# Which heads of which far chunks are copied before the maximum is taken, and which are reduced directly

### What does this kernel compute?

```python
scores = jnp.einsum('bhqd,bhkd->bhqk', Q, K) * scale
rel = jnp.clip(jnp.abs(jnp.arange(Mq)[:, None] - jnp.arange(Nk)[None, :]), 0, MAX_REL - 1)
scores = scores + rel_pos_bias[:, rel][None]
attn = jax.nn.softmax(scores, axis=-1)
out = jnp.einsum('bhqk,bhkd->bhqd', attn, V) @ Wo
...
x = x + out
x = x + jnp.tanh(layernorm(x) @ weight @ aux_weight1 @ aux_weight2 + bias)
```

### What does the change do?

Before, of the ten copied far chunks of a group (in order 0 to 9; chunk 12 is always reduced directly) the first four have all four heads copied, and the other six have three copied and one reduced directly. Now the first has all four copied, the second to fourth two copied and two reduced directly, and the other six all four copied. The two halves of a join are one head each where two are copied, else two heads each, and a join comes due with the chunk's last copied head.

```diff
-ALL_COPIED = 4
+HALF_COPIED = (1, 2, 3)
...
 def joined_heads(u, c):
-    return REP if COPIED_CHUNKS[u].index(c) < ALL_COPIED else REP - 1
+    return REP // 2 if COPIED_CHUNKS[u].index(c) in HALF_COPIED else REP
...
     def join(self, dve, u, i, half):
         c, r = PIECES[u][i]
-        if c not in COPIED_CHUNKS[u][1:] or r != REP - 1:
+        if c not in COPIED_CHUNKS[u][1:] or r != joined_heads(u, c) - 1:
             return
-        w, rows = width(c), slice(0, 2) if half == 0 else slice(2, joined_heads(u, c))
+        w, middle = width(c), joined_heads(u, c) // 2
+        rows = slice(0, middle) if half == 0 else slice(middle, 2 * middle)
```

### What did one profiled run look like?

How to read it: one execution, slowest core, us unless ns; L and a number is a source line. 1 busy time by engine, 2 the same in 40 slices (tenths; PEclk the granted TensorE clock), 3 DMA queues, 4 the chain that set the end, 5 groups by cost and what they waited for, 6 DMA issues and landing times.

```text
span 349.3 us, 8545 instructions; the slowest of 8 cores (341.6 to 349.3 us)
## 1 busy us (share of the span) xinstructions
PE 312.9 (90%) x3418; PEld 197.3 (56%) x3418; DVE 282.1 (81%) x412; ACT 227.1 (65%) x400; POOL 224.2 (64%) x198
## 2 busy tenths in 40 slices
PE   0968999999989899999699898979988997999994
PEld 0744655555544656556366555646655665677783
DVE  2668688979899659999949989995998996689753
ACT  4365654456442399987489796749967854667754
POOL 2018797988788546776635486763658675679740
PEclk9998989889899999999999999999999998999999
DMA  6975488999756674493100049320006200000000
GB/s 143 270 187 177 120 222 198 252 269 249 222 178 161 173 180 121 91 282 94 48 20 2 3 100 266 93 57 19 3 2 159 86 2 2 2 3 2 2 4 8
DMA packets 22791, 39.06 MB, mean 112 GB/s; under 512 B 3200, under 2 KB 14336, under 8 KB 22688
## 3 DMA queue, kind: packets, MB, share of 16 engines
q1 hardware_dynamic: 22752, 38.52, 41.4%
HBM read 28.13 MB, written 5.15 MB: 95 GB/s over the span
## 4 chain that ended last, share of the span: by engine, by line
PE 27%; DVE 24%; issue 7%; DMA 4%; ACT 3%; SPq 0%; ACTq 0%; DVEq 0%
DVE best L370 8%; PE banks L1154 6%; PE banks L1159 6%; DVE prob_lo L1304 5%; DMA table_words<-bias_scr 4%; PE banks L1171 4%; PE banks L1173 3%; PE banks L1169 3%; PE banks L309 3%; DVE banks L1297 3%; DVE tops L359 3%; DVE best L381 2%; DVE near_sum L355 1%; ACT prob L1247 1%; ACT seen_words L342 1%
## 5 line engine op out<-in xcount | busy, mean ns | idle before, releaser
L1393 POOL TENSOR_TENSOR prob_lo<-prob 128x512 bf16<-128x512 f32 x121 | 142.2, 1186 | 77.9 <-ACT prob L1247 77.1
L1247 ACT ACTIVATE prob<-banks 128x512 f32<-128x512 f32 x204 | 123.6, 623 | 46.9 <-PE banks L1159 30.1
L1169 PE MATMUL banks<-values,prob 128*128 128x64 f16 x816 | 95.9, 193 | 1.0 <-DVE prob_lo L1304 0.9
L1171 PE MATMUL banks<-values,prob 128*128 128x65 f16 x816 | 96.3, 196 | 0.0
L1173 PE MATMUL banks<-values,prob_lo 128*128 128x65 f16 x816 | 95.6, 193 | 0.0
L1169 PEld LDWEIGHTS banks<-values,prob 128*128 128x128 bf16 x816 | 77.6, 98 | 26.7 <-DVE prob_lo L1304 2.4
L1304 DVE TENSOR_TENSOR prob_lo<-prob 128x512 bf16<-128x512 f32 x83 | 73.6, 890 | 21.8 <-ACT prob L1247 21.7
L1171 PEld LDWEIGHTS banks<-values,prob 128*128 128x128 bf16 x816 | 76.7, 98 | 23.1 <-issue 0.6
L1154 PE MATMUL banks<-q_hihi,k_slot 128*128 128x512 f16 x204 | 77.8, 382 | 0.3 <-PEq L407 0.3
L1159 PE MATMUL banks<-q_low,k_slot 128*128 128x512 f16 x204 | 77.8, 381 | 0.0
L1173 PEld LDWEIGHTS banks<-values,prob_lo 128*128 128x128 bf16 x816 | 77.0, 100 | 0.0
(11 more groups left out here) (135 smaller groups left out, 366.0 us busy)
## 6 DMA issues: line engine op xcount, KB each, us to landing
table_words<-bias_scr SPq DMA_DIRECT2D x16, 512.0 KB, 7.8
tables<-in_cs_k SPq DMA_DIRECT2D x10, 512.0 KB, 6.8
ctxT<-in_ctxT SPq DMA_DIRECT2D x6, 512.0 KB, 9.3
k_scr<-k_slot SPq DMA_DIRECT2D x12, 256.0 KB, 3.9
k_slot<-k_scr SPq DMA_DIRECT2D x24, 128.0 KB, 3.3
k_slot<-k_scr SPq DMA_DIRECT2D x12, 256.0 KB, 4.7
k_slot<-k_slot SPq DMA_DIRECT2D x12, 128.0 KB, 3.1
k_slot<-k_slot SPq DMA_DIRECT2D x24, 64.0 KB, 3.8
```

The source lines that it names most:

```text
L1169: pe.matmul(o_ps[:, r, 0:D], prob_hi[:, n % P_BUFS, rows, 1], values[:, t, u, 0:D], start=(place == 0 and r == 0), stop=False, skip_group_ ...
L1171: pe.matmul(o_ps[:, r, :], prob_hi[:, n % P_BUFS, rows, 1], values[:, t, u, D:VCOLS], start=False, stop=False, skip_group_check=True)
L1247: act.activation(prob[:, n % P_BUFS, :], s_ps[:, n % S_BUFS, :], ACT.Exp, scale=1.0 / SCALE).then_inc(s_exp, 1)
L1393: pool.tensor_tensor(prob_lo[:, n % P_BUFS, :], prob[:, n % P_BUFS, :], prob_hi[:, n % P_BUFS, :, 1], ALU.subtract).then_inc(s_plo, 1)
```

### How long did it take before?

| | us |
|---|---|
| time, median of 2 runs | 350.59 |
| the profiled execution: its own time | 351.1 |
| the profiled execution: span of the slowest core (core 2) | 349.3 |
| TensorE matmul busy | 312.9 (90%) |
| VectorE busy | 282.1 (81%) |
| ScalarE busy | 227.1 (65%) |
| GpSimd busy | 224.2 (64%) |

### Did it help?

New time over old: 1.0307, so slower.

The changed kernel took 362.02 us against 351.23 us for the kernel before in the same comparison: a ratio of 1.0307, 95% interval 1.0285 to 1.0330. It is slower by 10.8 us, and outside the range of the prediction.

What follows compares the result with a forecast made beforehand. TensorE was taken as mostly held up by VectorE and ScalarE, so when each is full counts. Gains of 2.5 us in the first search and 0.5 in each other make 3.5: 350.6 - 3.5 = 347.1 us, between 342.5 and 352.0.

Steps and rivals of the forecast that it cites:

- the totals do not move: Three search stretches: still 30 copies, six direct reductions and the same joins per search, only at other chunks.
- the early work fits into the idle time of the first search: First search: 3.3 us added to VectorE fit into its 4.6 us of idle time; 2.5 us gained in all.
- ScalarE's relief: ScalarE loses six copies of 0.60 us early, 3.6 us, and gets them back later; the first search's chain runs through them.
- the mechanism for the second and third search: VectorE nearly full: of 3.3 us added, 1.6 find room, 1.7 are late; about 2.2 return later, 0.5 gained each.
- a join of half the width: On VectorE, second to fourth chunk: a join over 512 columns counted at 0.890 us, within 1.10 us more per chunk.
- the relief of the later chunks: Six later chunks: 0.55 us less VectorE work each, 3.3 us per search; about 2.2 counted in second and third.
- way to slower: Late 1.7 us delay last bias and table transfer, relief drowns, first search wins nothing: 354.0 us; over 2% slower given 0.05.

Runs made afterwards that it cites:

- late half of the change alone: The changed kernel with all four heads copied in all ten far chunks, so the early ones as before: 351.19 us, ratio 1.0148 to the kernel before.
- early half of the change alone: The changed kernel with the six later far chunks back to three copied and one direct, second to fourth as changed: 354.58 us, ratio 1.0268 to the kernel before.

### Why was the prediction wrong?

The prediction was 347.1 us, 3.5 us faster: the change only moves VectorE's work from the six later far chunks to the second to fourth, and what comes back later outweighs what is late early on. The measured time is 362.0 us against 351.2. Each search has two stretches here: the bias stretch, from the first to the last of the seven near-bias additions of a head group, and the one behind it, from there to VectorE's instruction that writes the bound. Copies are ScalarE's work, joins and direct reductions VectorE's.

**That the totals do not move was right.** VectorE is busy 281.7 us with the change against 282.1 before.

**That the early work fits into the idle time of the first search was wrong, and the profile before showed it.** The prediction counted 3.3 us of added work into the 4.6 us that VectorE was idle in 20 us, and 2.5 us of gain, as ScalarE is relieved. The bias stretch of that search, cut in two just ahead of the first join (kernel before, core 2; the third and fourth columns of times are VectorE and ScalarE):

```profile
121.47:130.84 9.37, 8.78 (x113) 5.13 (x111) 5.70 (x9) 8.14 (x17) 5.05 (x5) 1.00 0.69 167
130.84:141.10 10.26, 10.24 (x139) 6.14 (x138) 10.24 (x13) 10.26 (x21) 7.06 (x7) 1.00 0.38 104
```

All but 0.02 us of the idle time lies ahead of the first join. Behind it, where most of the added work runs, VectorE was busy 10.24 of 10.26 us, and ScalarE all of it. With the change three intervals between near-bias additions took 4.17 us each instead of 2.79, 3.73 and 3.50, one later interval fell from 4.10 to 2.78, and the bias stretch grew by 1.2 us where a gain was counted. ScalarE was relieved, from 18.40 to 14.76 us in that stretch, and waited for VectorE's biases instead, three times 1.61 us. When the added direct reductions were cut to 64 of their 512 columns, the three intervals fell to 3.20 us and the stretch to 18.07 us, 1.56 less than before the change (0.60 less with the late half of the change alone): with that work off VectorE, ScalarE's relief does count. VectorE is not wholly full in the changed stretch: in two of the three intervals it waits 0.45 us for copies.

**The main cause: in the stretch in which the near biases are added VectorE mostly sets the pace, and the change puts direct reductions there.** With that early half of the change alone the kernel's ratio to the one before was 1.0268 (1.0195 to 1.0341); with the whole change it is 1.0307. Over the six stretches (two in each of three searches) the early half alone costs 8.1 us, the late half alone 3.4 and both 11.7. With the early half the bias stretches of the three searches grew by 1.3, 2.3 and 2.6 us; in the second, 1.93 of the 2.34 us are VectorE's added busy time, in the first 0.45 of 1.33. Taking 3.4 us of that work away by cutting the reductions made the changed kernel's second bias stretch 3.0 us shorter, and taking 0.96 us away by cutting the joins made it 0.97 us shorter. Placed behind the biases instead, the same direct reductions cost 3.4 us over the six stretches and not 8.3. The prediction had the mechanism for the second and third search and mis-sized its terms: of 3.3 us of added work it let 1.6 find idle time and 1.7 be late. The added work was 1.93 us in the second search, as a join of half the width took 0.678 us and not the 0.890 that it was counted at, and none of it found room: the stretch grew by 2.34 us. The Trainium skill (Perfetto Trace Analysis, Identifying the Most-Contended Engine) goes by occupancy, the share of time in which an engine executes, to find the engine that limits. The trace agrees in the second search, where it is taken over the stretch concerned (20.35 of 21.86 us), and not in the first, over 20 us that mix a waiting half with a full one.

**The step that the sum failed at most is the relief of the later chunks.** The prediction let 3.3 us less of VectorE's work there come back as 2.5 us in the first search and 2.2 us in each other. On balance nothing came back. With the late half of the change alone, all four heads copied in every far chunk, the kernel was slower too, 1.0148 (1.0106 to 1.0189), though VectorE had less to do: in the second bias stretch 0.83 us less work and 1.27 us more time. A fourth copy is also the last thing that the join waits for. Before, the join began 1.90 us after a bias, behind a direct reduction that VectorE did meanwhile; now it waits for exponential, copy, exponential and fourth copy on ScalarE and begins 2.87 us after the bias, and the next bias stands behind the join. VectorE's waits for copies grew from 1.2 to 8.6 us. With these joins one step later in VectorE's order the waits fell to 2.6 us, and the ratio from 1.0307 to 1.0164 (1.0090 to 1.0237). Behind the last bias the stretches grew by 1.5, 0.5 and 1.1 us, though work was taken from them. In the second and third search VectorE waits for copies there as well; the kernel before and the changed one (core 3, second search):

```profile
DVE best L370 <- ACT seen_words L342: 0.4, 1, 0.4
...
DVE best L371 <- ACT seen_words L342: 3.0, 2, 1.5
```

On the cores where no piece of the bias table came late, VectorE was busy 29.81 of 30.30 us in the second search before and 27.88 of 30.22 with the change, and 29.01 of 29.68 against 27.87 of 30.19 in the third: 1.9 and 1.1 us less work, and no time, or a little more.

The prediction's way to slower (late biases, relief lost, 354.0 us) named two of the three things that happened, but counted no new wait and spared the first search. It let the relief drown in the table transfer. The transfer isn't needed for that: the relief is gone on the cores where the table came in time, too. Late pieces of it went with up to 3.3 us more in a search.

Not settled: why the first search loses 1.5 us behind its last bias. In the bias stretch of the third search the cut of the reductions gave back 1.3 us for 2.25 us of work, so there a part of the early loss is waiting. The six stretches sum to 11.7 us and the measured difference is 10.8; the slowest core is not the same in both, and the ratios of the two halves add to more than the whole (2.7 and 1.5% against 3.1), while their stretches add to a little less (8.1 and 3.4 us against 11.7).

### What carries over to other kernels?

Idle time is only room if it lies where the new work runs: cut the stretch at the instructions that the work stands between before counting slack. Moving an operation from an engine to its feeder is no relief when the first engine must then wait for the feeder's last result; see which instruction the in-order engine would do in the meantime, and place the consumer a step later if there is none. Equal totals say little: here VectorE's moved by 0.4 us and the time by 10.8.

### What did the runs show that was not expected?

A join's time is set more by GpSimd than by its size. In the kernel whose 18 joins of the half-copied chunks read 64 of 512 columns one took 0.17 to 0.19 us where no GpSimd subtraction ran or the running one ended 0.1 us after the join began, and up to 0.92 us beside one that had just begun (core 3):

```profile
130.55 0.91 DVE L372 TENSOR_TENSOR best<-best,seen_words 128x64 bf16<-128x64 bf16 x1
...
188.51 0.18 DVE L372 TENSOR_TENSOR best<-best,seen_words 128x64 bf16<-128x64 bf16 x1
```

```profile
130.38 1.04 POOL L1395 TENSOR_TENSOR prob_lo<-prob 128x512 bf16<-128x512 f32 x1 [0.43 <-ACT prob L1249]
```

The GpSimd instruction ends at 131.42 and the join at 131.46; of the 36 such joins on cores 2 and 3, each that began beside a GpSimd instruction ended within 0.1 us behind it. Joins over 512 columns took 0.41 to 1.14 us in the same way, while direct reductions from the score banks stayed at 0.68 to 0.69 us. The Trainium skill (Perfetto Trace Analysis, Optimizing Scalar/DVE Operations) says that GpSimd and VectorE share an SBUF read port; these rows agree for the joins, whose two inputs are both in SBUF. So two joins of half the width are not half as long each, and a mean of a join from another place (0.890 us in the prediction's sum, 0.678 us in the changed kernel) does not carry over.

TensorE's clock adds to the scatter of the cores. From the bound to the next group's first bias takes 6.26, 6.28 or 5.18 us on most cores, and in some gaps some 1.6 us more: in 3 of 24 gaps (three on each core) before, in 8 of 24 with the change, two of them on each of the two slowest cores. The granted clock of such a gap is 0.75 or 0.78 and that of the others 1.00. Behind the first bound of core 2 (start and end, length, TensorE first and the clock third from the end), with the change and before:

```profile
176.00:178.00 2.00, 1.94 (x19) 1.41 (x20) 0.50 (x1) 1.07 (x2) 0.00 (x0) 0.53 0.01 2
...
175.00:177.00 2.00, 2.00 (x30) 1.29 (x29) 0.78 (x2) 1.67 (x4) 0.00 (x0) 1.00 0.00 0
```

TensorE had stood idle for 1.48 us for the bound's row in both; then it ran at about half, the lower of its two levels (1.2 GHz), in one, and at 2.4 GHz in the other. This lies outside the six stretches; whether the change makes such gaps more frequent stays open.
